# Loads of W and loads and stores of x cut into four transfers of 32 partitions

**Profile.** One profiled execution on the slowest core, in us unless ns is written; L12 is line 12 of the kernel. 1 busy time (PEld: TensorE's weight loads), 2 busy tenths in 40 slices (PEclk: granted clock), 3 DMA queues, 4 the chain that ended last, 5 costly groups with the idle time before them and its releaser, 6 DMA issues.

```text
span 431.6 us, 7095 instructions
## 1 busy us (share of the span) xinstructions
PE 391.4 (91%) x2134; PEld 208.8 (48%) x2135; DVE 217.2 (50%) x427; ACT 211.4 (49%) x355; POOL 244.3 (57%) x229
## 2 busy tenths in 40 slices
PE   0798999998999999899899999899899999898894
PEld 0785656654444444445444555445444555353331
DVE  5673443245843245355833254356732353457785
ACT  1657866475644333366534433466543524454442
POOL 3360209999963973349964883169946754174021
PEclk9999999999999999999999999999999999999898
DMA  7999994705763434446664253455672255442356
GB/s 258 415 408 412 412 369 129 277 0 196 274 215 133 162 129 162 164 148 225 242 222 167 97 194 107 185 187 202 230 256 103 92 194 176 134 180 97 146 201 239
DMA packets 40943, 87.80 MB, mean 203 GB/s; under 512 B 4698, under 2 KB 5850, under 8 KB 38618
## 3 DMA queue, kind: packets, MB, share of 16 engines
q1 hardware_dynamic: 40922, 87.53, 55.5%
HBM read 53.67 MB, written 33.55 MB: 202 GB/s over the span
## 4 chain that ended last, share of the span: by engine, by line
PE 69%; issue 9%; ACT 7%; DVE 6%; DMA 6%; SPq 1%; ACTq 1%; DVEq 0%
PE ps_m L845 22%; PE ps_pre L997 17%; PE ps_x_T L822 10%; PE ps_p_T L831 8%; DMA x_rows<-in_L_ffn_weight_dram 6%; ACT scaled L580 4%; PE ps_oscale L995 4%; PE ps_pre L845 3%; DVE x_rows L788 2%; DVE ps_pre L797 2%; ACT x_T L502 2%; PE ps_p_T L839 1%; PE ps_pre L865 1%; PE ps_oscale L865 1%; ACT scaled L528 1%
## 5 line engine op out<-in xcount | busy, mean ns | idle before, releaser
L429 POOL TENSOR_TENSOR x_rows<-x_rows,bias_rows 128x512 f32<-128x512 f32 x128 | 158.7, 1276 | 48.9 <-PE ps_x_T L822 37.4
L797 DVE TENSOR_TENSOR ps_pre<-ps_pre,scaled 128x512 f32<-128x512 f32 x124 | 86.6, 698 | 170.9 <-ACT scaled L580 117.6
L997 PE MATMUL ps_pre<-m_rows,p_T 128*128 128x512 f32 x256 | 134.2, 605 | 7.3 <-DVE x_rows L788 6.8
L502 ACT ACTIVATE x_T<-ps_x_T 128x512 f32<-128x512 f32 x128 | 74.8, 597 | 125.0 <-PE ps_x_T L822 105.8
L845 PE MATMUL ps_m<-sign_w_T,g_parts 128*128 128x512 f16 x448 | 103.7, 379 | 3.3 <-ACT scaled L580 3.3
L580 ACT ACTIVATE scaled<-ps_oscale 128x512 f32<-128x512 f32 x128 | 76.2, 596 | 28.6 <-PE ps_oscale L995 27.7
L822 PEld LDWEIGHTS ps_x_T<-ident,x_rows 128*128 128x128 f32 x512 | 60.3, 140 | 57.3 <-issue 50.1
L788 DVE TENSOR_TENSOR x_rows<-ps_pre,x_rows 128x512 f32<-128x512 f32 x124 | 83.9, 681 | 0.0
L822 PE MATMUL ps_x_T<-ident,x_rows 128*128 128x128 f32 x512 | 76.1, 276 | 0.5 <-issue 0.2
L845 PEld LDWEIGHTS ps_m<-sign_w_T,g_parts 128*128 128x128 f16 x448 | 42.4, 98 | 60.5 <-issue 17.4
L455 POOL TENSOR_TENSOR g_parts<-g_full,g_parts 128x512 f16<-128x512 f32 x24 | 27.9, 1164 | 65.0 <-ACT g_parts L496 65.0
(11 more groups left out here) (111 smaller groups left out, 199.7 us busy)
## 6 DMA issues: line engine op xcount, KB each, us to landing
x_rows<-in_x_dram SPq DMA_DIRECT2D x32, 1024.0 KB, 5.1
out_dram<-x_rows SPq DMA_DIRECT2D x31, 1024.0 KB, 4.2
x_rows<-in_L_ffn_weight_dram SPq DMA_DIRECT2D x16, 1024.0 KB, 10.9
a_cols<-in_L_cond_A_dram SPq DMA_DIRECT2D x1, 1024.0 KB, 6.2
m_rows<-in_L_cond_B_dram SPq DMA_DIRECT2D x1, 1024.0 KB, 8.8
bias_rows<-in_L_ffn_bias_dram SPq DMA_DIRECT2D x1, 1024.0 KB, 9.7
out_dram<-x_rows SPq DMA_DIRECT2D x4, 256.0 KB, 3.7
out_scale_stack<-p_T SPq DMA_DIRECT2D x9, 32.0 KB
```

Of the source, the lines that this page charges most:

```text
L429: nc.gpsimd.tensor_tensor(xs, xs, biasb[:, q * QW:(q + 1) * QW], ALU.add).then_inc(xbias_ok, 1)
L502: nc.scalar.activation(xT[:, u % XTB], psT[:, u % 2, :].rearrange("p (t n) -> p t n", t=T), ACT.Copy).then_inc(xT_ok, 1)
L797: V.tensor_tensor(to, pre, by, ALU.mult).then_inc(mul_done, 1)
L997: mm(psPre[:, bank(k, s)], pT[:, k.par, t, :], m[:, sl], start=True, stop=True).then_inc(pre_done, 1)
```

**Timings so far.**

- time, median: 432.67 us
- profiled execution, its time and its span: 433.4 us, 431.6 us
- TensorE busy: 391.4 us (91%)
- granted clock of TensorE, mean: 0.992
- bytes moved, mean rate: 87.80 MB, 203 GB/s
- SP's instruction for a block of W, for a quarter of x (median): 0.328 us, 0.373 us
- idle of ScalarE ahead of signs, ended by a load of W: 17.2 us, 5 times

**Reference program.**

```python
Bx = einsum('bni,bri->bnr', x, B[ids])
h = einsum('bnr,bor->bno', Bx, A[ids])
routing = softmax(h @ gate_w.T)
in_scale, out_scale = routing @ in_channel_scale, routing @ out_channel_scale
out = x + (h * in_scale @ sign(weight).T * out_scale + bias)
```

**Patch.** Each transfer of a block of W, each load of a quarter of x and each store of a quarter (all but the last quarter of the last entry) is issued as four transfers in a row, over partitions 0-31, 64-95, 32-63 and 96-127. Bytes, runs of contiguous bytes, order between blocks and issuing engine stay. Each of the four adds 16 to the semaphore, so all thresholds become multiples of 64.

```diff
+    BANDS = [slice(b * CT, (b + 1) * CT) for b in (0, 2, 1, 3)]
...
             def load_x(src, par, q):
-                sp.dma_start(xb[:, par, :, q * QW:(q + 1) * QW],
-                             src[:, :, q * QW:(q + 1) * QW]).then_inc(x_in[par][q], 16)
+                for rows in BANDS:
+                    sp.dma_start(xb[rows, par, :, q * QW:(q + 1) * QW],
+                                 src[rows, :, q * QW:(q + 1) * QW]).then_inc(x_in[par][q], 16)
...
-                sp.dma_start(xb[:, 1, w % 4, :], w_v[w]).then_inc(w_in[w % 4], 16)
+                for rows in BANDS:
+                    sp.dma_start(xb[rows, 1, w % 4, :], w_v[w, rows]).then_inc(w_in[w % 4], 16)
...
-                    sp.dma_start(here[:, :, q * QW:(q + 1) * QW],
-                                 xb[:, k.par, :, q * QW:(q + 1) * QW]).then_inc(stored[k.par][q], 16)
+                    for rows in BANDS:
+                        sp.dma_start(here[rows, :, q * QW:(q + 1) * QW],
+                                     xb[rows, k.par, :, q * QW:(q + 1) * QW]).then_inc(stored[k.par][q], 16)
                     if ahead2:
 
-                        sp.wait_ge(stored[k.par][q], k.half(16, 16))
+                        sp.wait_ge(stored[k.par][q], k.half(64, 64))
                         load_x(after, k.par, q)
...
-                act.wait_ge(w_in[w % 4], 16 * (w // 4 + 1))
+                act.wait_ge(w_in[w % 4], 64 * (w // 4 + 1))
```

More of the change, by code:

```diff
@@ L355, in _ @@
                     split = par == 1 and q == Q - 1
-                    sp.wait_ge(stored[par][q], 16 * (NB // 2 + (T - 1 if split else 0)))
+                    n = 64 * NB // 2
+                    sp.wait_ge(stored[par][q], n + (0 if not split else 16 * T - 64))
         @block.gpsimd
@@ L903, in _ @@
             transpose_w(3)
-            transpose_x(0, 0, 16, None)
+            transpose_x(0, 0, 64, None)
             transpose_x(1, 0, None, None)
             def transpose_x0(u):
-                transpose_x(u, 0, 16 if u % CQ == 0 else None, u - 1)
+                transpose_x(u, 0, 64 if u % CQ == 0 else None, u - 1)
             def transpose_x1(u):
-                transpose_x(u, 1, 16 if u == 0 else None, C + u - 1)
+                transpose_x(u, 1, 64 if u == 0 else None, C + u - 1)
             for w in range(4, WT + 4):
@@ L974, in transpose @@
                             if u < C:
-                                loaded = k.half(16, 16 + 16 * k.par) if u % CQ == 0 else None
+                                loaded = k.half(64, 64 + 64 * k.par) if u % CQ == 0 else None
                                 transpose_x(u, 1 - k.par, loaded, k.at(C, C + u - 1))
                             else:
-                                loaded = k.half(16, 32) if u == C else None
+                                loaded = k.half(64, 128) if u == C else None
                                 transpose_x(u - C, k.par, loaded, k.at(C, C + u - 1))
```

**After the run.** The kernel now needs 6.9% more time.

The changed kernel takes 462.81 us (median of two runs, 461.92 and 463.7) against 432.67 us: 1.0694 times the time before, 95% interval 1.0659 to 1.0729, so 30.1 us slower. Its span in the profiled execution is 461.9 us against 431.6 us.

The account below looks back on a forecast made before the run. Transfers were taken to bound the kernel only while W comes in. On the 432.67 us before, 22 us for about 20 MiB in bands and 1 us for the last stores gave 456 us, between 434 and 484.

Parts of the forecast that it names:

- What bounds the kernel: Stage loading W, 16 to 61 us: DMA engines full at 409 to 413 GB/s, almost no slack to hide lost rate.
- Later stages: After W: engines half used at 165 GB/s, x some 10 us early, so slower transfers cost little; last stores 1 us.
- Issue by SP: SP's three added instructions per transfer, 0.33 us each for W, 1.3 us for a 2.54 us block, so SP stays ahead.
- The size of the loss: About 20 MiB in the full stage: at worst 1.66 us more per MiB, 33 us; two thirds taken, 22 us.
- The rival of half rate: Full stage: non-overlapping adjacent bands run at half of 413 GB/s, adding 51 us over 20 MiB, 483 us; chance 0.25.
- The other side: Full stage: alternating bands overlap, rate stays above 370 GB/s, issues hide; 436 us; chance of within 2% 0.25.

**Why the prediction was right, with one term too small.**

The main cause of the 30.1 us: in a transfer over 32 neighbouring partitions each packet takes longer, and the stage in which W is loaded is bound by the rate of these packets. A packet of 8 KB went from 313 to 515 ns, the full stage from 413 to 252 GB/s, and the first finished quarter was stored at 126.06 instead of 97.48 us. With the same number of transfers of the same 256 KB, each over all 128 partitions, the kernel took 434.07 us, equal to the kernel before within 0.3%; with 32 partitions in each but every fourth one, 436.48 us and 309 ns for a packet. So it is the choice of partitions that costs the time. The reading that fits all runs is that neighbouring partitions share a part of the ways into SBUF, onto which all 16 DMA engines then crowd; the runs show this only by which partitions are slow together.

- **What bounds the kernel.** The prediction said that transfers bound it only while W comes in, and that there is hardly slack. Right: with W alone in bands, and every load and store of x whole, the kernel took 454.57 to 462.78 us in four runs, 20.8 to 29.0 us more than before. ScalarE's wait for W grew from 17.2 to 48.0 us.
- **Later stages.** The prediction gave the loop no loss, because a quarter of x arrives some 10 us before its transposes, and the last stores 1 us. The outcome is right, the reason is not: from the first store to the end the kernel takes 335.8 instead of 334.1 us, but the slack is not 10 us everywhere. Before the change the first load of the loop had its last packet at about 107 us, 2 us before its transposes at 109.06 us; in the changed kernel TensorE waits 1.30 us there and 2.0 us for loads of x in all. With two halves of 64 partitions these waits were 8.3 us, and the same part took 344.2 us (478.5 - 134.35).
- **Issue by SP.** It held SP's added instructions to be hidden. Right here, though each took 0.42 us and not 0.33: with as many transfers, each cut along the columns over all 128 partitions, nothing measurable was lost. They may come into sight where the rate is full again: with every fourth partition the kernel was 0.8% above the kernel before.
- **The size of the loss, the step that missed.** The prediction bounded the cost of a MiB by the 4.2 us that a store alone takes, 1.66 us above the 2.54 us at 413 GB/s, and took two thirds of it, 22 us for 20 MiB. Measured: 1.05 MB / 250 GB/s = 4.19 us, 1.65 us more, so the whole of that bound, 33 us for 20 MiB, of which 28.6 us reached the first store. That the bound was hit is chance: it came from the latency of a single store, while the cause is slower packets. The forecast of 456 us was 6.8 us short.
- **The rival of half rate.** The prediction gave 483 us if adjacent bands don't overlap at all. The changed kernel stands between: its bands, which alternate between the two halves of the partitions, run at 252 GB/s. When neighbours in the queue lie on one side, the kernel is nearly there: 221 GB/s and 475.82 us with the bands in the order of their partitions, 224 GB/s and 481.4 us with two halves. The Trainium skill, SBUF — State Buffer, "Door 1: The DMA port swizzle", says that partitions 0-31 and also 0-63 reach 8 of the 16 ports, and 64-127 the other 8. The order of these three times agrees, and so does the run with every fourth partition, which by that section's formula touches all 16 ports: 387 GB/s from 16 to 32 us.
- **The other side.** The prediction's way to no change was that alternating bands overlap and keep the rate above 370 GB/s. They overlap a little: 252 against 221 GB/s, 14% more, and no further.

Why the alternating order gains only that much is open: that the engines run nearly in step, and so meet on the same side for most of the time, is argued and not shown. Whether the row of bias, through which the chain now runs (83.33 us to 99.8 us), costs something beyond what the late W costs was not tried. That each band reads a narrow stretch of HBM is not the main cause: with W read from HBM as every fourth row but written to neighbouring partitions the kernel took 446.71 to 467.04 us in four runs (median 461.62), and with the same reads and every fourth partition 435.88 to 436.64. Whether the order of the rows has a smaller share is open.

**What to carry to other kernels.**

When a transfer is cut, look at which partitions each piece covers before counting pieces: cutting along the columns cost nothing measurable (0.1%), cutting into bands of neighbouring partitions 6.9%, and into halves 11.3%. If the pieces have to be sets of rows, take every fourth partition for each piece. In the profile the sign is a full DMA share at a low rate, 1.03 at 252 GB/s, with slower packets of the same size, 515 instead of 313 ns. Whether other queues would help there was not tried.

**What the runs showed of the hardware.**

- The DMA share says nothing of how well the engines run: 1.02 at 413, 1.03 at 252 and at 221 GB/s.
- Two halves of 64 partitions are slower than four bands in the same order (481.4 against 475.82 us) though their full stages run alike (224 and 221 GB/s); the difference lies behind the first store (344.2 against 338.1 us).
- With W late, TensorE's granted clock fell to a mean of 0.72 from 16 to 32 us, so to 1.2 GHz for part of that stretch, after TensorE had waited for signs of W (3.3 us before 21.71 us). The chain there is made of loads of W, so this cost does not show on it. From 47.30 us, where the chain passes through TensorE at a granted clock of 0.50, it does: 24 matmuls take 4.29 us where they took 2.93 us before, so about 1.4 of the 30.1 us is this clock.
- Kernels with only W in bands, or with W read as every fourth row, varied by 8 and 20 us between runs, while the kernel with every fourth partition varied by 0.8 us (435.88 to 436.64).
